# A graph layer on one core: one ScalarE table for logarithm and exponential, early chunks finished between the groups, late stores on two queues, and GpSimd making the last one-hot matches

**Profiler page.** The page is one execution under the profiler, slowest core; times in us unless marked ns, Lnnn a source line. Parts: engine busy times, 40 slices in busy tenths (PEclk is TensorE's granted clock), DMA queues, the critical chain, the costliest instruction groups (busy, mean ns, idle before and its releaser), DMA issues.

```text
span 1169.6 us, 19640 instructions
## 1 busy us (share of the span) xinstructions
PE 948.1 (81%) x5407; PEld 785.7 (67%) x5407; DVE 732.6 (63%) x1150; ACT 569.0 (49%) x1764; POOL 832.9 (71%) x907
## 2 busy tenths in 40 slices
PE   3995699999999999997336878778787788787886
PEld 2764577787888888887335666666666666665665
DVE  8433355544553454676266888788777778778984
ACT  3331123322222222231045777777777777778774
POOL 6777567777777777777447777777777777777750
PEclk9999675766665567898777999999999999999988
DMA  6797855643444355674222433333333333333312
GB/s 198 173 208 200 217 122 144 185 122 99 132 124 121 103 151 168 186 211 157 100 89 80 109 105 107 104 99 105 108 105 108 103 99 105 108 106 97 96 45 57
DMA packets 91254, 147.83 MB, mean 126 GB/s; under 512 B 19240, under 2 KB 46904, under 8 KB 91186
## 3 DMA queue, kind: packets, MB, share of 16 engines
q1 hardware_dynamic: 57810, 73.84, 22.7%
q0 software_dynamic: 26848, 55.60, 16.1%
q10 hardware_dynamic: 6528, 17.60, 7.0%
HBM read 97.12 MB, written 49.84 MB: 126 GB/s over the span
## 4 chain that ended last, share of the span: by engine, by line
POOL 36%; PE 35%; issue 14%; DMA 7%; DVE 4%; ACT 2%; SPq 1%; ACTq 0%; DVEq 0%; POOLq 0%
POOL msg L697 33%; PE ps_sum L963 15%; PE ps_b L1014 11%; DMA ring<-sorted_table 6%; PE ps_cap L934 3%; PE ps_mt L970 3%; POOL sorted_table L676 3%; DVE bank L1295 1%; POOL bank L687 1%; PE ps_sum L960 1%; PE ps_cap L914 1%; DMA sorted_table<-msg,place_t 1%; PE ps_sum L1065 1%; DVE stats L1188 0%; DVE bank L1273 0%
## 5 line engine op out<-in xcount | busy, mean ns | idle before, releaser
L676 POOL DMA_INDIRECT sorted_table<-msg,place_t x416 | 398.5, 958 | 143.5 <-issue 122.9
L697 POOL DMA_INDIRECT msg<-h_table,rows x416 | 398.3, 957 | 138.7 <-issue 125.8
L770 ACT ACTIVATE msg<-ps_b,w_t 128x128 f32<-128x128 f32 x416 | 118.6, 368 | 373.8 <-PE ps_b L1014 369.9
L1065 PEld LDWEIGHTS ps_sum<-bank 128*128 128x128 f32 x1664 | 209.5, 198 | 59.0 <-issue 53.6
L963 PE MATMUL ps_sum<-ring,bank 120*125 120x128 f32 (+2 forms) x1200 | 214.1, 348 | 32.0 <-DVE bank L1273 18.2
L963 PEld LDWEIGHTS ps_sum<-ring,bank 120*125 120x125 f32 (+2 forms) x1200 | 201.1, 257 | 40.6 <-issue 33.1
L1065 PE MATMUL ps_sum<-bank 128*128 128x64 f32 x1664 | 203.3, 277 | 2.9 <-DVE bank L1429 2.9
L1295 DVE TENSOR_SCALAR bank<-ps_mt,part_col 64x512 f32<-64x512 f32 x104 | 77.1, 742 | 201.4 <-PE ps_mt L970 201.4
L1014 PE MATMUL ps_b<-hwin,bank 64*128 64x128 f32 x832 | 171.5, 367 | 13.2 <-DVE bank L1295 12.7
L1014 PEld LDWEIGHTS ps_b<-hwin,bank 64*128 64x128 f32 x832 | 145.8, 261 | 34.3 <-DVE bank L1295 22.2
L1422 DVE TENSOR_TENSOR_SCAN bank<-ps_cap,bank 128x511 f32<-128x511 f32 x104 | 133.2, 1281 | 3.7
(11 more groups left out here) (156 smaller groups left out, 1005.3 us busy)
## 6 DMA issues: line engine op xcount, KB each, us to landing
m<-in_edge_attr_dram SPq DMA_DIRECT2D x103, 256.0 KB, 2.7
ring<-sorted_table SPq DMA_DIRECT2D x50, 309.4 KB
sorted_table<-m ACTq DMA_DIRECT2D x4, 2887.5 KB, 19.8
ring<-sorted_table SPq DMA_DIRECT2D x24, 462.0 KB
ring<-sorted_table SPq DMA_DIRECT2D x18, 470.2 KB
sorted_table<-msg,place_t POOLq DMA_INDIRECT x416
msg<-h_table,rows POOLq DMA_INDIRECT x416
sorted_table<-m ACTq DMA_DIRECT2D x3, 1650.0 KB, 12.8
```

The costliest lines, as they stand in the source:

```text
L676: nc.gpsimd.indirect_dma_start(sorted_table[:, :], bass.IndirectOffsetOnAxis(ap=place_t[:, n, j:j + 1], axis=0), msg[:, s, j, :], None).th ...
L697: nc.gpsimd.indirect_dma_start(gathered[:, g % LANDING, j, :], None, h2_table[:, :], bass.IndirectOffsetOnAxis(ap=rows[:, g, j:j + 1], axi ...
L770: copied = nc.scalar.activation(msg[:, s, j, 0:D], ps_b[:, b, j, :], ACT.Copy, scale=w_t[:, g, j:j + 1])
L1065: mm = pe.matmul(ps_sum[:, b, q * WINDOW:(q + 1) * WINDOW], ec[:, b, q, j, :], oh[:, b, j, :], start=(j == 0), stop=(j == LANES - 1))
```

**Old kernel.**

| what | value |
|---|---|
| time, median of 3 runs | 1172.0 us (1167.26 to 1172.07) |
| profiled execution, its own time | 1171.4 us |
| its span | 1169.6 us |
| busy: PE, PEld, DVE, ACT, POOL | 81%, 67%, 63%, 49%, 71% |
| chain that ended last | POOL 36%, PE 35%, issue 14%, DMA 7%, DVE 4%, ACT 2% |
| gathers of the second layer (L697), 416 | 398.3 us busy, 957 ns each; the last begins about 1131 |
| GpSimd compare of 114x125 (L687) | 596 ns each |
| granted TensorE clock from 1060, 1110, 1148, 1155 us on | 0.93, 0.91, 0.51, 0.96 |
| turned group copied by ScalarE (L793), to the next group's turn (L1075) | copy begins 1134.95 and takes 0.59; turn begins 1138.29 |
| stores of the output on SyncE's queue | 18, the first begins at 1154.3, the last at 1165.0 |
| last add of VectorE (L1467) | begins at 1163.60, takes 0.28 |

**Task.**

```python
h = jnp.maximum(_layernorm(x, axis=-1), 0.0)
x = x + _L0_gnn_ref(h, edge_weight, src, dst)      # (h + 3 * sum of w * h[cols]) / 4
h = jnp.maximum(_layernorm(x, axis=-1), 0.0)
# _L1_gnn_ref(h, edge_attr_128, mlp_w, mlp_b, scale, src, dst):
m = node_feats[src] + edge_feats
mx = jax.ops.segment_max(m, dst, num_segments=n)
ex = jnp.exp(m - mx[dst])
denom = jax.ops.segment_sum(ex, dst, num_segments=n)
a = ex / denom[dst]
agg = jax.ops.segment_sum(m * a, dst, num_segments=n)
h = jax.nn.relu(agg @ mlp_w.T + mlp_b)
return h * scale + node_feats                       # then x + this
```

**Patch.** ScalarE loads one table that holds both logarithm and exponential ahead of the second layer. Its late logarithms and exponentials alternate chunk by chunk. The matmuls that turn the early chunks back, the adds of VectorE and the stores stand between the last 16 groups; the PSUM bank that they need is one of the two that took the turned groups, so each group is now turned into one bank and TensorE waits for the copy of the group before. ScalarE's queue stores the last 13 partitions of the late chunks. For the last three groups GpSimd makes the one-hot matrix with four comparisons, after its gathers. Some semaphores are merged (left out below).

```diff
@@ -426,8 +427,11 @@
             return ps_cap[:, 1, 0:n] if c < EARLY else ps_mt[:, c % 2, 0:n]
 
         def back_bank(c, n):
-            return (ps_cap[0:NP_, c % 2, 0:n] if c % 4 < 2
+            return (ps_mt[0:NP_, 1, 0:n] if c < EARLY else ps_cap[0:NP_, c % 2, 0:n] if c % 4 < 2
                     else ps_b[0:NP_, c % 2, :, :].rearrange("p j e -> p (j e)")[:, 0:n])
+
+        def made_last(g):
+            return isinstance(g, int) and g >= G - LAST_MATCHES
 
         def window_start(eng, i, k, d):
             g = group(i, k, d)
@@ -574,7 +578,7 @@
                       .then_inc(rest_loaded, 16)
             for c, ch in enumerate(OUTS):
                 sp.wait_ge(out_done, c + 1)
-                for p0, p1 in PARTS:
+                for p0, p1 in PARTS[0:1 if c >= EARLY else 2]:
                     sp.dma_start(blocks(out)[p0:p1, ch[0]:ch[-1] + 1, :],
                                  rs[p0:p1, ch[0]:ch[-1] + 1, :]).then_inc(out_written, 16)
             sp.wait_ge(out_written, 32 * NOUT)
@@ -699,6 +703,18 @@
                         bass.IndirectOffsetOnAxis(ap=rows[:, g, j:j + 1], axis=0)) \
                       .then_inc(m_ready[g % LANDING], 16)
 
+            nc.gpsimd.tensor_scalar(rel_last[:, :, :], rel_minus[:, G - LAST_MATCHES:G, :], -1.0, None, ALU.mult) \
+              .then_inc(rel_turned, 1)
+            pool.wait_ge(rel_turned, 1)
+            for i in range(LAST_MATCHES):
+                g = G - LAST_MATCHES + i
+                pool.wait_ge(sums_done, g - 1)
+                if g - 2 < G - LAST_MATCHES:
+                    pool.wait_ge(oh_done, g - 1)
+                for j in range(LANES):
+                    mark = nc.gpsimd.tensor_scalar(oh[:, g % 2, j, :], iota_w[:, :], rel_last[:, i, j:j + 1], None,
+                                                   ALU.is_equal)
+                mark.then_inc(last_matched, 1)
             for c, ch in list(enumerate(OUTS))[EARLY:]:
                 cols = acc_t[:, 1, ch[0] * NP_:(ch[-1] + 1) * NP_]
                 pool.wait_ge(guess_done, guesses(c))
@@ -781,6 +797,7 @@
             act.wait_ge(short_written, 16 * NCH)
             nc.scalar.activation(warm[:, :], eps_col[:, :], ACT.Sqrt)
             normalize(1, h2_done, 0)
+            nc.scalar.preload_act_table_set("natural_log_exp_and_others")
             nc.scalar.activation(warm[:, :], eps_col[:, :], ACT.Exp)
 
             def step(i, k, live):
@@ -790,8 +807,8 @@
                     act.wait_ge(mt_done, g + 1)
                     if live(3):
                         act.wait_ge(scan_done, g - 1)
-                    nc.scalar.copy(mt[:, b, :], ps_mt[:, b, :]).then_inc(evac_done, 1)
-                if live(2):
+                    nc.scalar.copy(mt[:, b, :], ps_mt[:, 0, :]).then_inc(evac_done, 1)
+                if live(2) and not made_last(group(i, k, 2)):
                     g, b = group(i, k, 2), k % 2
 
                     if live(3):
@@ -875,11 +892,14 @@
             act.wait_ge(added, G)
             for c in range(EARLY, NOUT):
                 ln(OUTS[c][0] * NP_, (OUTS[c][-1] + 1) * NP_)
-            for c in range(EARLY, NOUT):
                 act.wait_ge(ln_done, guesses(c))
                 exp_minus(OUTS[c][0] * NP_, (OUTS[c][-1] + 1) * NP_)
             for c in range(EARLY, NOUT):
                 relu(c, OUTS[c], mlp_done, relu_done)
+            for c in range(EARLY, NOUT):
+                act.wait_ge(out_done, c + 1)
+                act.dma_start(blocks(out)[WIDE:NP_, OUTS[c][0]:OUTS[c][-1] + 1, :],
+                              rs[WIDE:NP_, OUTS[c][0]:OUTS[c][-1] + 1, :]).then_inc(out_written, 16)
 
             with act.If(out_of_windows(act)):
                 act.wait_ge(aggr_done, 2 * NBLK + 1)
@@ -1057,7 +1077,10 @@
                     g, b = group(i, k, 3), (k - 3) % 2
 
                     pe.wait_ge(mul_done, g + 1)
-                    pe.wait_ge(oh_done, g + 1)
+                    if made_last(g):
+                        pe.wait_ge(last_matched, g - (G - LAST_MATCHES) + 1)
+                    else:
+                        pe.wait_ge(oh_done, g + 1)
                     if live(5):
                         pe.wait_ge(added, g - 1)
                     for q in range(2):
@@ -1069,25 +1092,29 @@
                     g, b = group(i, k), k % 2
 
                     pe.wait_ge(m_summed, g + 1)
-                    if live(2):
-                        pe.wait_ge(evac_done, g - 1)
+                    if live(1):
+                        pe.wait_ge(evac_done, g)
                     for j in range(LANES):
-                        mm = pe.transpose(ps_mt[:, b, j::LANES], m[:, k, j, :], ident[:, :])
+                        mm = pe.transpose(ps_mt[:, 0, j::LANES], m[:, k, j, :], ident[:, :])
                     mm.then_inc(mt_done, 1)
 
-            def mlp(c, ch, relu_sem, done):
+            def mlp(c, ch, relu_sem, out_sem, done):
 
                 n0, n1 = ch[0] * NP_, (ch[-1] + 1) * NP_
                 before = c if c < EARLY else c - 1
                 if before > 0 and c not in (EARLY, EARLY + 1):
                     pe.wait_ge(relu_sem, before)
+                if c == EARLY + 1:
+                    pe.wait_ge(out_sem, EARLY)
                 pe.matmul(mlp_bank(c, n1 - n0), w_tr[:, :], acc_t[:, 1, n0:n1], start=True, stop=True) \
                   .then_inc(done, 1)
 
             def scale_back(c, ch, relu_sem, out_sem, done):
 
                 pe.wait_ge(relu_sem, c + 1)
-                if c >= 4:
+                if 1 <= c < EARLY:
+                    pe.wait_ge(out_sem, c)
+                if c - 4 >= EARLY:
                     pe.wait_ge(out_sem, c - 3)
                 bank = back_bank(c, len(ch) * D)
                 for q in range(len(ch)):
@@ -1099,16 +1126,16 @@
                 if (t - 4) // 2 in range(EARLY) and t % 2 == 0:
                     c = (t - 4) // 2
                     pe.wait_ge(agg_done, c + 1)
-                    mlp(c, OUTS[c], relu_done, mlp_done)
+                    mlp(c, OUTS[c], relu_done, out_done, mlp_done)
+                if (t - 6) // 2 in range(EARLY) and t % 2 == 0:
+                    c = (t - 6) // 2
+                    scale_back(c, OUTS[c], relu_done, out_done, back_done)
 
             pipeline(pe, step, 3, early=early)
 
-            pe.wait_ge(relu_done, EARLY)
-            for c in range(EARLY):
-                scale_back(c, OUTS[c], relu_done, out_done, back_done)
             for c in range(EARLY, NOUT):
                 pe.wait_ge(agg_done, c + 1)
-                mlp(c, OUTS[c], relu_done, mlp_done)
+                mlp(c, OUTS[c], relu_done, out_done, mlp_done)
                 if c > EARLY:
                     scale_back(c - 1, OUTS[c - 1], relu_done, out_done, back_done)
             scale_back(NOUT - 1, OUTS[-1], relu_done, out_done, back_done)
@@ -1471,13 +1498,13 @@
             def early(t):
                 if (t - 3) // 2 in range(EARLY) and t % 2 == 1:
                     aggregate((t - 3) // 2, OUTS[(t - 3) // 2])
+                if (t - 7) // 2 in range(EARLY) and t % 2 == 1:
+                    finish((t - 7) // 2, OUTS[(t - 7) // 2], back_done, out_done)
 
             dve.wait_ge(r_done, 1)
             dve.wait_ge(acc_zero, ZERO_CUTS)
             pipeline(dve, step, 4, early=early)
 
-            for c in range(EARLY):
-                finish(c, OUTS[c], back_done, out_done)
             for c in range(EARLY, NOUT):
                 aggregate(c, OUTS[c])
             for c in range(EARLY, NOUT):
```

More of the change, by code:

```diff
@@ L56 @@
 CLEARERS = 32
+LAST_MATCHES = 3
 ZERO_CUTS = 8
@@ L250, in gnn_kernel @@
         scale_diag = sb("scale_diag", [D, D])
+        rel_last = sb("rel_last", [P, LAST_MATCHES, LANES])
         reach = sb("reach", [G, 1])
@@ L285, in gnn_kernel @@
         window_cols = sem("window_cols")
-        part_told = sem("part_told")
         eps_ready = sem("eps_ready")
@@ L298, in gnn_kernel @@
         short_written = sem("short_written")
-        src_real = sem("src_real")
-        dst_real = sem("dst_real")
+        ends_real = sem("ends_real")
         rel_done = sem("rel_done")
-        same_done = sem("same_done")
         caps_ready = sem("caps_ready")
@@ L366, in gnn_kernel @@
         oh_done = sem("oh_done")
+        last_matched = sem("last_matched")
+        rel_turned = sem("rel_turned")
         sums_done = sem("sums_done")
@@ L607, in _ @@
             nc.gpsimd.iota(part_col[:, :], pattern=[[1, 1]], base=0, channel_multiplier=1,
-                           allow_small_or_imprecise_dtypes=True).then_inc(part_told, 1)
+                           allow_small_or_imprecise_dtypes=True).then_inc(window_cols, 1)
             nc.gpsimd.memset(prev_g[:, :], -1).then_inc(lists_set, 1)
@@ L900, in _ @@
             pe.wait_ge(idents_ready, 2)
-            pe.wait_ge(dst_real, 1)
+            pe.wait_ge(ends_real, 1)
             pe.transpose(ps_cap[0:1, 1, 0:G], dst_f[:, 0:1], ident[0:G, 0:G]).then_inc(base_turned, 1)
@@ L989, in _ @@
```

(20 more changed lines are left out.)

**Predicted.** GpSimd's gathers pace the groups until 1110 us, then ScalarE's and VectorE's work per group, then the final chain. Gains 2.4 + 2.3 + 0.7 = 5.4 us, with fewer tail stores 6 us: 1166.0 us, range 1161.0 to 1171.0.

**Outcome.** Change in run time: -0.32%.

| | before | changed |
|---|---|---|
| median | 1171.32 us (11 runs) | 1168.14 us (11 runs) |
| ratio, 95% interval | | 0.9968 (0.9954 to 0.9982) |
| profiled execution, its own time and its span | 1171.4, 1169.6 us | 1165.38, 1163.6 us |
| busy PE, PEld, DVE, ACT, POOL | 81%, 67%, 63%, 49%, 71% | 80%, 67%, 63%, 48%, 72% |

The ratio stands for 3.7 us, with 2.1 to 5.4 us as its interval. The two profiled executions differ by 6.0 us of span, but 1.7 us of that had arisen by the start of the last gather (1130.6 before, 1128.9 after). So the three stretches that follow are read by themselves, each measured from events inside it.

A forecast was written before the change was run, and what follows sets the result against it.

The forecast's parts named there:

- a price here, about 0.6 us: Last groups: the add and turn-back of early chunks, now between the groups, return about 0.6 us of the gain.
- its way to the other side: Turned-back chunks and stores within the groups delay work 1 to 2 us a chunk, low clock takes tail's gain: about 1179 us.
- The last groups: Last three groups: ScalarE's differences and a Relu go, exponential released 2.0 us earlier, sums shorter; 1.5 to 3.2, say 2.4 us.
- a gap of 1.81 us: Before TensorE's last sums: without this gap the sums, 3.68 us at a clock of 0.51, may take 1.9 us.
- The tail: From the first late logarithm through the late matmuls: second table load goes, each exponential follows its logarithm; 2.3 us net.
- the last quotient comes some 4 us earlier: Tail: 6.1 us from first logarithm to VectorE's first quotient become 2 to 2.5 us, bringing the last quotient some 4 us earlier.
- the lower clock would return about half: Tail: three chunks of matmuls start on an idle TensorE, perhaps at the lower clock, returning about half; 2.3 us net.
- The stores: End of kernel: two queues for six late stores save about 0.7 us; the last store was issued 1.1 us after the last add.
- since twelve stores leave the tail: Tail: a little more gain as twelve stores leave it, taking the sum from 5.4 to 6 us.
- The single bank for turned groups: Last groups: the single evacuation buffer has over 2 us of slack and costs nothing.

**Why the forecast held in its direction and overstated the gain.**

The forecast was 1166.0 us, 6 us less than the 1172.0 known then; measured were 1168.14 against 1171.32 us, ratio 0.9968 (0.9954 to 0.9982), or 3.7 us less. The time lay in the range of 1161 to 1171 us. The chance given to a gain of over 0.5% (0.49) was somewhat too high beside the 0.43 for within 0.5%, which is what came.

**The main cause is that GpSimd makes the one-hot matches of the last three groups.** With this part alone on the kernel before, the ratio was 0.9976 (0.9960 to 0.9992), 2.8 us; no other part that was run alone gained. With this part alone taken out of the changed kernel it was 0.9994 (0.9977 to 1.0011), 3.1 us above the changed kernel, though the two intervals overlap by a little. ScalarE needed 1.06 and 0.51 us a group for differences and ReLU, in a stretch where the gathers no longer set the pace. GpSimd made the four comparisons of a group in 1.67 to 1.70 us, off the path. From VectorE's last add of edge features to the last window add the kernels with ScalarE's matches took 15.07, 15.18, 15.18 and 16.75 us; with GpSimd's matches and the early chunks behind the groups 12.66 and 12.67 us. That is about 2.4 us. With the early chunks between the groups it is 1.0 to 1.4 us (13.73 to 14.23 against 15.18). The single bank for turned groups and the second store queue were never run alone, so what they add stays open.

**The early chunks between the groups gave nothing that can be measured.** The changed kernel with them behind the groups had a ratio of 0.9963 (0.9947 to 0.9978), not to be told from the changed one. With this as the only large part of the change (beside the single bank and the second store queue) the kernel was slower, 1.0016 (1.0005 to 1.0026). The trace shows two prices. Among the last groups, matmuls and adds of the chunks cost 1.07 us or more (13.73 to 14.23 against 12.66). The forecast had reckoned with a price here, about 0.6 us, so the term was under-sized; its way to the other side, 1 to 2 us a chunk and 1179 us in all, didn't come. And the early chunks had filled the tail: their 36 matmuls gave TensorE work, and six adds VectorE, while the exponentials were made. In the kernel before, the first 12 of these matmuls ran at half speed themselves (2.83 us) and the last 12 at full speed (1.47 us), as did the late chunks' matmuls behind them. With the early chunks gone TensorE idled 4.5 us and then had a granted clock of 0.50 from 1152.4 to 1156.4 us. Nor is that filling sure to help: with GpSimd's matches alone on the kernel before, the second table load held the exponentials up, TensorE idled 2.5 us between the early and the late chunks, and the late chunks' first four matmuls took 2.92 us instead of 1.94. Of the 1.9 us by which the early chunks alone were slower, the traces show 0.7 to 0.8: from VectorE's last add of edge features to the end they took 32.5 us, against 31.8 in the kernel before without the 1.7 us that a low clock added to its last sums, and 31.7 with table and order alone. The rest stays open.

**The one table gave back what the move exposed.** On the kernel before, table and order alone changed nothing (1.0001, 0.9989 to 1.0012): the first exponential began 5.0 us before VectorE got to its quotient. In the changed kernel, two tables and all logarithms first cost 0.35 of a per cent (1.0003 against 0.9968), and the tail (from the last window add to the last output add) was 12.75 instead of 9.87 us: the first exponential began 2.7 us behind the first logarithm instead of 0.64, as the load of 1.28 us and two more logarithms stood where nothing else was left to do, and TensorE's matmuls stayed at half speed longer. The same edit is worth nothing or 2.9 us of the tail, by what else fills the time. Table and order were changed together in both runs, so the share of each is not shown. The Trainium skill, "ScalarE: Activation LUTs", section "Table sets: the hidden batching unit", says that a logarithm followed by an exponential needs one load with the set that has both; the traces agree: the two loads of 1.28 us each in the tail are gone. With table and order alone no time was saved.

**The steps of the sum.** The last groups: forecast 2.4 us, the two traces differ by 3.0 (16.75 against 13.73). But 1.7 us of this is the last sums at 3.68 instead of 2.00 us, which the forecast put down to a gap of 1.81 us. Three kernels with gaps of 1.74, 1.74 and 1.80 us before the same sums had them in 2.00 us, one of them with the same code in these groups as the kernel before. That step failed in its reason: the gap need not bring the low clock with it, and the low clock here is most likely that one profiled execution's (how often it comes is not known), and the code's own gain in this stretch is 1.0 to 1.4 us (15.18 to 14.23 or 13.73). The tail: forecast 2.3 us, measured 1.17 (11.04 to 9.87); this term was over-sized, twice what came. Its step "the last quotient comes some 4 us earlier" is what missed: from the last window add to the last quotient it was 8.24 us before and 5.76 after, 2.5 us less. The forecast had taken 0.47, 0.37 and 0.78 us for one logarithm, exponential and product, means over two wide chunks and a narrow one; the wide ones take 0.6, 0.52 and 0.98 us. That the lower clock would return about half was right: with TensorE kept busy by matmuls without use the tail was 8.57 us, 1.30 less. Not foreseen was that GpSimd's product and VectorE's steps hold each other up: 1.35 instead of 0.98 us and 1.23 instead of 0.55 us. With the product on VectorE 0.58 us of the tail came back (9.29 us). The stores: forecast 0.7 us, the traces show 0.38 from the last add to the end of the span (5.72 to 5.34), within what kernels with the same stores vary by (5.01 to 5.57), so no gain of the second queue is shown. These three make 2.5 to 3.0 us with 1.0 to 1.4 for the groups, and 4.6 us with the 3.0 of the two traces; the measured 3.7 us lies between. A further 0.6 us "since twelve stores leave the tail" was given no reason and was not found. The single bank for turned groups was said to cost nothing; in the changed kernel TensorE waited before its turns for VectorE's add (18.6 us in two waits) and never for the copy, as forecast.

**What to carry to other kernels.**

When paced work runs out, look at which engine is then full and which is empty, and move work from the one to the other in the last rounds only: here three groups' matches on the idle GpSimd were most of the gain. Before clearing "late" work out of a tail, ask what waits beside it: work that fills VectorE and keeps TensorE's clock up during a wait for another engine can be free where it stands, and moving it may uncover a table load and a half clock. Test the parts of a combined change one at a time from both sides, since a part can be worth nothing alone and 0.35% in company.

**What the runs showed of the hardware.**

- Product on GpSimd and arithmetic on VectorE with two inputs in SBUF, at the same time: GpSimd's took 1.35 us and VectorE's 1.23 and 0.79 us. GpSimd's product of 375 columns took 0.98 to 0.99 us beside VectorE's adds with one input in PSUM; VectorE's steps of 375 columns took 0.54 to 0.55 us in the kernel without GpSimd's product. The Trainium skill, "SBUF — State Buffer", section "SBUF: two separate sides", calls the port pair of the two "an exclusive lock, not a bandwidth split", which also binds a VectorE instruction with two SBUF inputs against a GpSimd one that reads SBUF; the trace agrees: VectorE's step that began at 1151.10 us ended only at 1152.33, and took 0.55 us where GpSimd did nothing.
- GpSimd's comparisons of 64 columns took 0.42 us each (1.67 us for four) beside VectorE's scans of 1.28 us, which stayed at 1.28; the scans have one input in PSUM.
- TensorE idle for 4.4 us: granted clock 0.69 in that stretch and 0.50 (1.2 GHz) in the 4.0 us after, six matmuls in 1.49 instead of 0.82 us. With 3.6 us of matmuls in that place it was 1.00 throughout. After 2.5 us without work the late chunks' first four matmuls took 2.92 us in one kernel, and after 1.7 and 2.0 us 1.94 us in others. A gap of 1.7 to 1.8 us before the last sums went with 2.00 us for them in three kernels and with 3.68 us in one.
